# Extra TensorE products in five waits of the last part of a fused graph network kernel

## The diff under test

`keep_busy(n)` issues n products of one tile of the recurrent weights (128 x 128) with another 512 columns of them, in the fp32r format, into bank 0 of G. No semaphore is waited for or raised by them, and nobody reads what they write. TensorE issues 11 of them ahead of x2T, half 0, 6 ahead of s2, half 0, and 13 ahead of agg, half 0, of the last body; 22 ahead of `features`; and 19 ahead of `rows`: 71 in all. Nothing else is changed.

```diff
+WARM_DRAIN = {("x2T", 0): 11, ("s2", 0): 6, ("agg", 0): 13}
+WARM_FEATURES, WARM_ROWS = 22, 19
...
+            def keep_busy(products):
+
+                for _ in range(products):
+                    mm(G[:, 0, :], whh[:, HI, 0, 0:D], whh[:, HI, 1, :], start=True, stop=True)
+
             def steps():
                 for step, h, t in PLAN:
+                    if t == BODIES - 1 and (step, h) in WARM_DRAIN:
+                        keep_busy(WARM_DRAIN[step, h])
                     fused_step(step, h, t)
...
+            keep_busy(WARM_FEATURES)
             ring(pe, features)
+            keep_busy(WARM_ROWS)
```

## The computation

```python
x = _layernorm(x + _L0_gnn_ref(x, adj, adj, ...))   # three times (adj*adj) @ (h @ W), relu between
x = _layernorm(x + _L1_gnn_ref(x, adj, ...))        # two graph convolutions, then LSTMs over windows of 1 to 4 nodes
x = _layernorm(x + _L2_gnn_ref(x, adj, ...))        # graph attention, softmax over the neighbours
x = _layernorm(x + _L3_gnn_ref(x, adj, ...))

# _L3_gnn_ref
agg = jnp.einsum('nm,bmd->bnd', A_hat, features)
x = agg.reshape(-1, d)
h = jax.nn.relu(_batchnorm(x @ W1.T + b1, g1, be1))  # statistics over all batches and nodes
out = h @ W2.T + b2
out = _batchnorm(out, g2, be2)                       # again over all batches and nodes
```

## Where the time went without the edit

| | us |
|---|---|
| median of 3 runs | 1421.4 (1420.81 to 1422.79) |
| the profiled execution's own time | 1423.57 |
| its span | 1421.7 |
| PE busy (share of span) | 1354.3 (95%) |
| DVE busy | 1195.9 (84%) |
| ACT busy | 933.7 (66%) |

### One profiled run, no edit

The page is one execution under the profiler, slowest core; times in us unless marked ns, Lnnn a source line. Parts: engine busy times, 40 slices in busy tenths (PEclk is TensorE's granted clock), DMA queues, the critical chain, the costliest instruction groups (busy, mean ns, idle before and its releaser), DMA issues.

```text
span 1421.7 us, 25202 instructions
## 1 busy us (share of the span) xinstructions
PE 1354.3 (95%) x8676; PEld 1195.2 (84%) x8676; DVE 1195.9 (84%) x3631; ACT 933.7 (66%) x1973; POOL 287.8 (20%) x427
## 2 busy tenths in 40 slices
PE   8899999999999999999999999999999999867976
PEld 7789898989898989999898989898989988754443
DVE  3668889888989888888988888988888888886777
ACT  4456676676757666666667675756666666755858
POOL 0111211212121212111121212121211112210057
PEclk9899999999999999999999999999999999988999
DMA  3000000101000000001010100000000100045424
GB/s 114 16 8 9 16 31 2 45 1 38 8 31 16 31 16 16 31 9 38 2 44 1 38 9 31 15 31 16 16 31 9 38 1 16 16 154 201 148 99 169
DMA packets 29887, 55.42 MB, mean 39 GB/s; under 512 B 3394, under 2 KB 4676, under 8 KB 29636
## 3 DMA queue, kind: packets, MB, share of 16 engines
q1 hardware_dynamic: 29764, 53.84, 10.8%
HBM read 28.66 MB, written 25.17 MB: 38 GB/s over the span
## 4 chain that ended last, share of the span: by engine, by line
PE 81%; DVE 12%; ACT 4%; POOL 2%; issue 1%; SPq 0%; DMA 0%; ACTq 0%; DVEq 0%; POOLq 0%
PE G L829 30%; PE F L723 12%; PE F L734 7%; PE F L907 4%; PE F L820 3%; PE F L711 2%; PE F L702 2%; PE F L813 2%; PE F L692 2%; PE F L752 2%; PE F L746 2%; PE F L758 2%; PE F L807 2%; PE F L790 2%; PE F L766 1%; PE F L740 1%
## 5 line engine op out<-in xcount | busy, mean ns | idle before, releaser
L987 ACT ACTIVATE G<-G,gbias 128x512 f32<-128x512 f32 (+2 forms) x448 | 239.9, 539 | 118.8 <-PE G L829 118.0
L829 PE MATMUL G<-XW,wih 128*128 128x256 f32 (+2 forms) x1584 | 293.0, 323 | 5.7 <-DVE XW L1296 3.3
L829 PEld LDWEIGHTS G<-XW,wih 128*128 128x128 f32 x1584 | 240.1, 190 | 25.3 <-DVE XW L1296 4.9
L829 PE MATMUL G<-hs,whh 128*128 128x256 f32 (+2 forms) x1152 | 207.0, 315 | 0.3 <-DVE hs L1301 0.2
L589 POOL TENSOR_TENSOR XW<-H,XW 128x256 fp32r<-128x256 f32 (+1 forms) x112 | 103.3, 941 | 470.7 <-ACT XW L995 469.0
L723 PE MATMUL F<-y2T,w 128*128 128x512 f32 x768 | 191.2, 398 | 7.0 <-DVE y2T L1171 7.0
L829 PEld LDWEIGHTS G<-hs,whh 128*128 128x128 f32 x1152 | 171.7, 189 | 8.2 <-DVE hs L1306 0.5
L723 PEld LDWEIGHTS F<-y2T,w 128*128 128x128 f32 x768 | 140.1, 188 | 40.0 <-issue 10.1
L1000 ACT ACTIVATE tanhc<-cell 128x512 f32<-128x512 f32 (+2 forms) x176 | 89.9, 511 | 52.1 <-DVE cell L1270 28.4
L734 PE MATMUL F<-w,h2T 128*128 128x128 f32 x1024 | 119.5, 275 | 0.0
L734 PEld LDWEIGHTS F<-w,h2T 128*128 128x128 f32 x1024 | 118.1, 192 | 1.2
(11 more groups left out here) (195 smaller groups left out, 2807.9 us busy)
## 6 DMA issues: line engine op xcount, KB each, us to landing
xin<-in_x SPq DMA_DIRECT2D x32, 256.0 KB, 2.6
x_dram<-x SPq DMA_DIRECT2D x32, 256.0 KB, 2.0
hpre_dram<-E SPq DMA_DIRECT2D x32, 256.0 KB, 2.0
X<-hpre_dram SPq DMA_DIRECT2D x8, 1024.0 KB, 9.4
X<-x_dram SPq DMA_DIRECT2D x8, 1024.0 KB, 5.6
out_rows<-fin SPq DMA_DIRECT2D x32, 256.0 KB, 2.0
AGG<-in_l_wihT SPq DMA_DIRECT2D x1, 1024.0 KB, 7.1
AGG<-in_l_whhT SPq DMA_DIRECT2D x1, 768.0 KB, 7.7
```

The source lines that it names most:

```text
L829: i = mm(o, weights[:, a, g * D:(g + 1) * D], data[d], start=first and (a, d) == PASSES[0], stop=last and (a, d) == PASSES[-1], skip_group ...
L987: act.activation(gact[:, 0:width] if g == GATE_G else G[:, g, 0:width], G[:, g, 0:width], ACT.Tanh, bias=gbias[:, p - 1, g:g + 1], scale=1 ...
```

## Measured

New time over old: 0.9954, so close to no change.

The changed kernel takes 1414.44 us (median of 6 runs, 1412.65 to 1415.96); the kernel before took 1421.01 us beside it (median of 6, 1419.89 to 1422.79). The ratio is 0.9954, with a 95% interval of 0.9945 to 0.9964: faster by 5 to 8 us. Of the ten runs of the kernel with fillers ahead of the features only, one took 7711.08 us, over five times the others, and it is left out of its ratio.

What follows compares the result with a forecast made beforehand. It took half-rate TensorE products behind five waits, not the waits themselves, as the removable cost. Gains of 2.4, 1.7, about 2.0 and 0.5 us sum to 6.6, less about 0.8 for a dip: 1415.6 us, range 1413.3 to 1420.0.

Steps and rivals of the forecast that it cites:

- Features: First feature products, on TensorE alone: 4.92 us granted 0.50 give back 2.4 us at full clock.
- Rows: First two groups of the rows, which gate the first statistics: 3.35 us at half rate give 1.7 us, kept downstream.
- Aggregation and statistics: Stretch 1283.87 to 1291.29: about 2.0 us shorter, copies and subtractions taking part of the clock's 2.6 us.
- The attention ahead of it: Around s2, VectorE nearly always busy: of 6.73 us at 0.50 only 0.5 us comes back.
- The fillers' own length: Groups of 11, 6, 13, 22, 19 last about 2.5, 1.4, 3.0, 5.1, 4.4 us, delaying nothing at full clock.
- the strongest way to the other side: Clock falls during fillers, 0.46 us each; 13, 22, 19 overrun by up to 2.4, 3.8, 3.3 us: about 1431 us.
- one dip of the clock: Allowance for a clock that still dips once: about 0.8 us taken off the summed gain.
- The extra instructions as such: Rival for 16-column fillers: instructions issued or stream layout pay, whatever they multiply; total near 1414.4 us; no chance given.
- A gain of the rows that later waits eat: Rival for rows' fillers: faster first two groups lost in a later wait, stage 60.9 us, total as before; no chance given.

## Review

### Why the prediction was right, and which terms were off

The names of the steps: x2T and s2 are the first transposes and the first scores of the last unit's attention, agg and stat its aggregation and the products for the hidden layer's statistics, features and rows the two stages behind. Fillers are the added products. Lengths of stages are from one trace for each kernel. "The transposes" as a mark are the products that bring the last unit's LSTM results back; they stand ahead of every filler.

**The main cause.** The kernel is 0.46% faster (0.36 to 0.55%) because TensorE's clock stays at its full level through waits in which it used to fall. Before, agg and stat, the first 4.9 us of the features and the first 3.4 us of the rows were granted 0.50, the level of 1.2 GHz; after, they are granted 1.00. The work of the other engines that TensorE waits for is not shorter: from the last product of stat to the first of the features it takes 6.35 us in both traces. The same 71 instructions with 16 columns each in place of 512 left the clock at 0.50 or 0.51 in all three stretches and the time within its uncertainty of before (ratio 0.9998, 0.9987 to 1.0008).

The Trainium skill, page "TensorE: Matmul & The Clock Gate", section "Part 1: The HAM clock gate", says that the gate has these two levels and sets them by how busy the array has been; the traces agree, with 0.50 behind the waits left idle and 1.00 behind the filled ones.

**Features: right.** I reckoned that 4.92 us at half rate give back 2.4 us, as TensorE alone sets that stage. It fell from 63.17 to 60.58 us, by 2.6 us; against the other traces without fillers there (62.09 to 63.14 us) it would be 1.5 to 2.6 us. With only the 22 fillers ahead of it, it was 60.58 us again, while the rows behind it started at 0.50.

**Rows: right.** I reckoned 1.7 us, kept although later VectorE, ScalarE and GpSimd set the pace. The stage fell from 60.89 to 59.16 us, and with the 19 fillers alone it was 59.16 us again. What the first products gain is not lost later in that stage.

**Aggregation and statistics: right, though I put it a little too high.** I said 2.0 us, and the stretch from the first agg product to the first feature product went from 13.77 to 11.99 us, by 1.8 us. The 13 fillers ahead of agg alone gave 12.16 us. In the traces with none there it varied from 12.99 to 13.77 us, so the gain can be as small as 0.8 us.

**The attention ahead of it: this term failed.** I said that holding the clock around s2 gives 0.5 us. Agg came 0.19 us later. The chain of work that ended last shows why. Start, duration and piece, before and then after (nmax is the row maximum of the scores, F the second attention products):

```profile
1275.34 0.70 DVE nmax L1242
...
1279.11 1.17 PE F L807 x8
```

```profile
1272.90 0.70 DVE nmax L1253
...
1276.67 1.84 PE F L809 x8
```

Counted from the last unit's transposes, the row maximum came at 16.18 us before and at 15.53 us after: the gain was there, 0.65 us. Then the second attention products took 1.84 us and not 1.17, for the clock had now fallen at 1276.99 and the stretch from 1276.99 to 1280.80 was granted 0.55. That gave the 0.65 us back. With the last unit's fillers alone the same happened: 1.69 us for these products, and agg at 24.88 us. What failed is that the term took the clock to stay full from s2 to agg. Between them there are other waits of 0.7 to 1.4 us that the change leaves alone, and in both these traces the clock fell after them, 19.6 to 19.8 us behind the transposes. With only the 17 fillers ahead of x2T and s2, the second attention products ran at 1.00 in the traced execution, and the clock fell only behind them, at 22.4 us; agg came at 24.06 us, not 24.71. So the term's size was right, and whether it survives depends on when the clock falls. In the timed runs this pair of groups is worth 0.09%, with an interval of -0.01 to 0.18%: whether it pays on average stays open.

**The fillers' own length: right but for one group.** I gave 0.23 us for each at full clock and said that none would delay real work while the clock is full. The 22 took 5.16 us (5.1 said) inside a wait of 6.35. The 13 met the low clock and took 4.29 us in place of 3.0; ahead of agg alone, at full clock, they took 3.21 us. VectorE's norm, which agg needs, was done before them:

```profile
1280.95 1.09 DVE L1170 TENSOR_SCALAR x<-x,lnmv,lnr 128x128 f32<-128x128 f32 x4
```

It ended at 1282.04 and agg began at 1282.27, so this cost at most 0.2 us. It is the small form of the overrun that I gave as the strongest way to the other side. At half rate throughout a filler would take about 0.46 us; that is an estimate, twice the 0.23 us, and no trace has a whole group at the low clock.

**The sum.** My terms came to 6.6 us, less 0.8 for one dip of the clock. The stages behind the transposes gave 5.9 us by the traces, and one dip did come. No row gave the 0.8 us; it was a guess, and that it lies near what the dip cost (0.67 us in the attention products and up to 0.2 us at agg) is luck. Terms slightly too small (features) and too large (aggregation) also offset each other. The timed difference is 6.6 us with an interval of about 5.1 to 7.8. The traced spans differ by 7.7 us, and 1.8 of that lies ahead of every filler. I also said that TensorE is 84 to 99% busy up to the last gates; that leaves out the start, where it is 66% over the first 20 us and about 75% over 40 to 60 us, and no term rests on it.

**Rivals.** The extra instructions as such are ruled out by the fillers of 16 columns. A gain of the rows that later waits eat is ruled out by 59.16 us twice. A loss downstream of each stage is not seen in the times: the pieces timed alone gave ratios of 0.9979 for the features, 0.9980 for the rows and 0.9980 for the last unit, each with an interval of about 0.001 either way, which adds up to 0.6% and is compatible with the 0.46% of the whole.

### What to carry to other kernels

Where TensorE waits for a chain of small operations ahead of a stretch that it bounds, look at the granted clock behind the wait: half its low time is what filler products can give back, where TensorE alone sets that stretch. Here groups that ended 0.8 to 1.4 us before the data kept the clock full; the same number of products with 16 columns, which ended 4.00 us before the features, did not. Check that the clock is full where the fillers start: the 13 that met the low clock took 4.29 us and not 3.21. Look also at the short waits that stay unfilled: in two traces the clock fell after a row of them of 0.7 to 1.4 us and took a gain of 0.65 us back, so add up a gain only as far as the next such stretch.

### What the hardware showed that I had not expected

**The clock's falls are not at fixed places.** In the six traces without full-width fillers ahead of the features, the low clock at their start cost 1.5 to 2.6 us (stages of 62.09 to 63.17 us, against 60.58 when held). The rows cost 1.7 to 2.6 us (60.84 to 61.72, against 59.16). The clock's first fall in the last unit came 5.4 to 7.7 us behind the transposes where nothing was filled; its second fall came 23.2 us behind them in the trace before and 19.1 us in one with fillers ahead of the rows only; the earlier fall moved the first agg product from 24.7 to 26.2 us. The page "TensorE: Matmul & The Clock Gate" of the Trainium skill says in its section "Part 1: The HAM clock gate" that the gate's view of activity runs freely and isn't tied to the program; the spread seen here agrees with that, though no run here tests it.

**Two held stages repeat to a few hundredths of a microsecond.** Features to rows is 60.58 us in both traces with their fillers, and rows to end is 59.16 us in both, where the traces without such fillers spread by about 1 us. The earlier stages with fillers do not repeat so well: agg to features is 11.93 to 12.16 us, and transposes to agg 24.06 to 24.90 us.

**The part ahead of all fillers varies by 4 us** (1255.60 to 1259.55 us to the last unit's transposes), and the granted clock explains it only in part. Over 40 to 60 us it was 0.74 before and 0.83 after, but 0.74 in the trace with the shortest part too; from 1200 us on it was 0.94 before and 1.00 in that one. The rest stays open. A difference of two single spans is therefore worth little here; a stage between two marks is worth much more.
